# Seven block products a step in both attention halves, and head weights multiplied in plain float32, in a decoder layer kernel

## The diff under test

Both halves use one step function, `slot`, with seven block products a step. In the first half the summed weights are thus needed as soon as they are made: TensorE waits for their low parts before it uses them, and ScalarE (`keep`), GpSimd (`add`, `value_sums`) and VectorE (`add_product`, `value_sums`) do in the first half what they did in the second alone. The block that only the eight-product form needs (heads 0, columns 1 of a pair) isn't cut into high and low parts any more, and `t4` lies with the other weights. The product of `w_uv` and `w_out` is one plain float32 matmul straight from the buffer that the DMA fills; the cuts into high and low parts on ScalarE and GpSimd (`cut_half`) are gone.

```diff
-            def absorb_half(m, s, n, i, use, taken):
-                pe.wait_ge(w_lo_done, cuts(m, s, n))
-                pe.wait_ge(q_taken, taken)
-                low = ring_low[i]
-                three_passes(pe, qbank[use % 2][:], uv_hi[:], low[:, 0:DV], proj_hi[:],
-                             low[:, DV + n * CH:DV + (n + 1) * CH], True, True).then_inc(ab_mm, 1)
+            def absorb_half(m, s, kind, n, i, use, taken=None):
+                if n:
+                    pe.wait_ge(ql_out, latents(m, s))
+                else:
+                    at = absorbed(kind, s)[3]
+                    pe.wait_ge(ring_in[i], 16 * (ITEMS // 2 * m + (AHEAD + at) // 2 + 1))
+                    pe.wait_ge(q_taken, taken)
+                pe.matmul(qbank[use % 2][:], ring[i][:, 0:DV], ring[i][:, DV + n * CH:DV + (n + 1) * CH],
+                          start=True, stop=True).then_inc(ab_mm, 1)
...
-            def output(m, s, bl):
-                pair, _ = place(s)
-                for n in range(2):
-                    pe.wait_ge(added, 4 * (STEPS * m + s) + 2 * bl + n + 1)
-                    for h in range(PAIR):
-                        at, weight = VALUE_OF[bl][h], wvo[pair][block_of(h, n)]
-                        ins = three_passes(pe, outb[n][:], val_hi[s % 2][:, at], val_lo[s % 2][:, at],
-                                           weight[:, 0], weight[:, 1], h == 0, h == PAIR - 1)
-                    ins.then_inc(out_ready, 1)
...
+            def weights_made(m, s, kind, op):
+                if kind in ("full", "switch") and s in (0, 2):
+                    pe.wait_ge(made_lo, cut_made(m, place(s)[0], op))
...
-            def slot_first(m, s, end, kind, first):
-                use = USE[kind]
+            def slot(m, s, end, kind, first):
+                use, part = USE[kind], absorbed(kind, s)
+                sooner = s in ROPE_AT and kind in ("full", "switch") and not opens(m, s, 1)
                 next_scores(m, s, end, kind, first)
-                output(m, s, 0)
-                next_latent(m, s, end, kind, first)
-                values(m, s + 1, group_of(kind, s + 1))
-                part = absorbed(kind, s)
-                if part and part[0] == "B":
-                    absorb_half(m, s, 0, (AHEAD + part[3]) % 2, use[s] + 1, first + use[s])
-                output(m, s, 1)
-                if s in ROPE_AT:
-                    next_rope(m, s, kind, first)
+                product_1(m, s, kind, first)
+                product_2(m, s)
+                if s + 1 < end:
+                    values(m, s + 1, group_of(kind, s + 1))
+                else:
+                    cross_turn(1)
+                product_6(m, s, kind)
+                next_latent(m, s, end, kind, first, range(QT - 1))
+                if is_late(m, s):
...
+                else:
+                    product_5(m, s, kind)
+                    product_7(m, s, kind)
+                    next_latent(m, s, end, kind, first, range(QT - 1, QT))
+                    if part and part[0] == "B":
+                        absorb_half(m, s, kind, 0, (AHEAD + part[3]) % 2, use[s] + 1, first + use[s])
+                    if sooner:
+                        next_rope(m, s, kind, first, (0,))
+                    product_3(m, s)
+                    product_4(m, s, kind)
+                if s in ROPE_AT and end > STEPS:
+                    next_rope(m, s, kind, first, (1,) if sooner else (0, 1))
                 if part:
...
-                        absorb_half(m, s, 1, i, bank_use + 1, first + bank_use)
+                        absorb_half(m, s, kind, 1, i, bank_use + 1)
...
     ScalarE:
-            def cut_half(n, i, part):
-                act.wait_ge(ab_mm, part + n)
-                if n == 0:
-                    act.activation(uv_hi[:], ring[i][:, 0:DV], ACT.Copy)
-                act.activation(proj_hi[:], ring[i][:, DV + n * CH:DV + (n + 1) * CH], ACT.Copy).then_inc(w_hi_done, 1)
...
+            def slot(m, s, end, kind, first):
...
+                keep(m, s, group, "P1")
+                keep(m, s, group, "P2")
+                if opens(m, s):
+                    rope(0, 1)
+                if s + 1 < end:
+                    direct_values(m, s + 1)
...
     GpSimd:
-            def cut_half(m, s, n, i):
-                pool.wait_ge(w_hi_done, cuts_high(m, s, n))
-                low = ring_low[i]
-                if n == 0:
-                    pool.tensor_tensor(low[:, 0:DV], ring[i][:, 0:DV], as_f32(uv_hi[:]), ALU.subtract)
-                cols = slice(DV + n * CH, DV + (n + 1) * CH)
-                pool.tensor_tensor(low[:, cols], ring[i][:, cols], as_f32(proj_hi[:]), ALU.subtract).then_inc(w_lo_done, 1)
...
+                add(m, s, group, 0)
...
+                add(m, s, group, 1)
...
+                if of:
+                    make_low(m + of[0], of[1], LOWS[:2] if s == 1 and not opens(m, s, 1) else LOWS[:1])
...
     VectorE:
+            def sum_heads(q, p, use):
+                whole, count = made_whole[p], first_made(q, p)
+                left, right = qbank[use % 2][:], qbank[(use + 1) % 2][:]
+                dve.tensor_tensor(whole["t2"], right, whole["t1"], ALU.subtract).then_inc(made, 1)
+                dve.tensor_tensor(whole["t3"], right, whole["t3"], ALU.subtract).then_inc(made, 1)
+                dve.wait_ge(made, count + 2)
+                dve.tensor_tensor(whole["t4"], left, whole["t2"], ALU.subtract).then_inc(made, 1)
+                dve.wait_ge(made, count + 4)
                 dve.sem_inc(q_taken, 2)
...
+            def slot(m, s, end, kind, first):
...
+                if of := making(kind, s):
+                    sum_heads(m + of[0], of[1], use[s - 1] + 1)
+                    add_product(m, s, group, "P6", 1, 0)
+                if s + 2 < end:
+                    largest(m, s + 2)
...
+                if s + 1 < end:
+                    direct_values(m, s + 1)
+                if of:
+                    add_product(m, s, group, "P5", 1, 1)
+                    add_product(m, s, group, "P7", 1, 1)
+                if s + 1 < end and not late:
+                    value_sums(m, s + 1)
+                if not of:
+                    add_product(m, s, group, "P5", 1, 1)
...
```

More of the change, by code:

```diff
@@ L669, in wvo_of @@
                 return wvo_d[q][:, p, 2 * CH * first:2 * CH * (first + n)]
[L671 to L675, removed]
             def store_wvo(q, p):
-                sp.wait_ge(made_lo, (len(MADE) - 1) * (2 * q + p + 1))
-                for j in (1, 0):
+                sp.wait_ge(made_lo, first_made(q, p) + len(MADE))
+                for j in range(3):
                     sp.dma_start(wvo_of(q, p, j), as_f32(wvo_runs[p][j][:]).rearrange("p o a n -> p (o a n)")).then_inc(
@@ L914, in _ @@
             full_quad(0)
-            with sp.Fori(1, QUADS - 1) as q:
+            with sp.Fori(1, QUADS - 2) as q:
                 full_quad(q)
+            full_quad(QUADS - 2, then_later=True)
             switch_quad(QUADS - 1)
@@ L1267, in out_free, with product_1 @@
                 return adds_later(m, s) - ADDS + 1 + list(before).index(name) - STAGED
-            def product_1(m, s):
+            def weights_made(m, s, kind, op):
+                if kind in ("full", "switch") and s in (0, 2):
+                    pe.wait_ge(made_lo, cut_made(m, place(s)[0], op))
+            def product_1(m, s, kind, first):
                 pair, _ = place(s)
-                if s in (0, 2):
+                if kind in ("full", "switch"):
+                    pe.wait_ge(q_taken, first + (USE[kind][0] + 3 if pair else -3))
+                elif s in (0, 2):
                     pe.wait_ge(wvo_in[pair], 16 * len(RUNS[pair]) * (m - QUADS + 1))
@@ L1373, in next_latent, with next_rope @@
                     latent(u, s % 2, use[s], first + use[s] - 1, ks)
-            def next_rope(m, s, kind, first):
+            def next_rope(m, s, kind, first, halves):
                 use = USE[kind]
@@ L1382, in next_rope @@
                         pe.wait_ge(cq_in[ROPE_AT[s]], 16)
-                rope(ROPE_AT[s], use[s] + 1, first + use[s])
-            def slot_first(m, s, end, kind, first):
-                use = USE[kind]
-                next_scores(m, s, end, kind, first)
-                pair, _ = place(s)
-                pe.wait_ge(q_taken, first + (use[0] + 3 if pair else -3))
-                output(m, s, 0)
-                next_latent(m, s, end, kind, first)
-                values(m, s + 1, group_of(kind, s + 1))
-                part = absorbed(kind, s)
-                if part and part[0] == "B":
-                    absorb_half(m, s, 0, (AHEAD + part[3]) % 2, use[s] + 1, first + use[s])
-                output(m, s, 1)
-                if s in ROPE_AT:
-                    next_rope(m, s, kind, first)
+                for half in halves:
+                    rope_half(ROPE_AT[s], half, use[s] + 1 + half, first + use[s] + half)
+            def slot(m, s, end, kind, first):
```

(154 more changed lines are left out.)

290 lines of the change are left out of this document (98 added, 192 removed).

## The program it belongs to

```python
c_q = hidden @ w_q_down                         # 384 wide
c_kv = hidden @ w_kv_down                       # 128 wide
q_lat = einsum('bhsd,hdr->bhsr', q_nope, w_uk)
scores = (q_lat @ c_kv.T + q_rope @ k_rope.T) / sqrt(192)
probs = softmax(where(causal, scores, min))
out_lat = einsum('bhst,btr->bhsr', probs, c_kv)
out = einsum('bhsr,hdr->bhsd', out_lat, w_uv)   # then joined over heads
x = x + out @ w_out                             # 4096 -> 1024
...
```

## The kernel as it stood

| | |
|---|---|
| time, median of 3 runs | 1969.47 us (1968.48 to 1969.69) |
| the profiled execution's own time | 1969.31 us |
| its span in the profile | 1967.5 us |
| TensorE busy | 1955.3 us (99%) |
| VectorE (DVE) busy | 1456.9 us (74%) |
| ScalarE (ACT) busy | 1033.6 us (53%) |
| GpSimd (POOL) busy | 807.4 us (41%) |
| DMA | 393.12 MB, mean 200 GB/s |
| share of TensorE in the chain that ended last | 87% |

### Profiler output for the unedited kernel

One profiled execution on the slowest core, in us unless ns is written; L12 is line 12 of the kernel. 1 busy time (PEld: TensorE's weight loads), 2 busy tenths in 40 slices (PEclk: granted clock), 3 DMA queues, 4 the chain that ended last, 5 costly groups with the idle time before them and its releaser, 6 DMA issues.

```text
span 1967.5 us, 31709 instructions
## 1 busy us (share of the span) xinstructions
PE 1955.3 (99%) x10240; PEld 1653.5 (84%) x10240; DVE 1456.9 (74%) x2414; ACT 1033.6 (53%) x2408; POOL 807.4 (41%) x699
## 2 busy tenths in 40 slices
PE   9999999999999999999999999999999999999999
PEld 7887888888888888888888888888888777888887
DVE  6867666666666666667777777777778889896676
ACT  5454545454445454534555555555556557776441
POOL 5445435353534343533656555565565511000000
DMA  9838363636363636469455462644628277456644
GB/s 357 318 104 294 137 236 132 240 126 242 123 249 118 252 115 256 159 249 341 167 206 167 154 228 75 224 155 156 229 84 300 73 256 263 190 214 234 247 150 172
DMA packets 88615, 393.12 MB, mean 200 GB/s; under 512 B 9696, under 2 KB 10208, under 8 KB 69472
## 3 DMA queue, kind: packets, MB, share of 16 engines
q1 hardware_dynamic: 88544, 392.21, 56.5%
HBM read 236.46 MB, written 155.71 MB: 199 GB/s over the span
## 4 chain that ended last, share of the span: by engine, by line
PE 87%; DVE 4%; DMA 1%; issue 0%; ACT 0%; POOL 0%; DVEq 0%; ACTq 0%
PE at_qbank L57 7%; PE at_qbank L56 7%; PE at_qbank L55 7%; PE at_out L55 6%; PE at_out L57 6%; PE at_out L56 6%; PE at_score L1211 6%; PE at_out L1258 5%; PE at_out L1262 5%; PE at_out L1259 5%; PE at_score L1202 3%; PE at_turned L1223 3%; PE at_qbank L1563 2%; PE at_score L1563 2%; PE at_out L1563 2%; PE at_value L56 2%
## 5 line engine op out<-in xcount | busy, mean ns | idle before, releaser
L1733 ACT ACTIVATE at_probs<-at_probs,at_row_stats 128x128 f32<-128x128 f32 x512 | 198.6, 389 | 168.3 <-DVE at_row_stats L2506 168.3
L2549 DVE TENSOR_TENSOR at_acc<-at_out,at_acc 128x512 f32<-128x512 f32 x320 | 219.5, 690 | 58.7 <-PE at_out L1262 58.3
L2165 POOL TENSOR_TENSOR at_probs<-at_probs,at_row_stats 128x512 f32<-128x512 f32 x128 | 133.6, 1044 | 279.6 <-DVE at_row_stats L2511 279.6
L1739 ACT ACTIVATE at_pT_hi<-at_turned 128x512 fp32r<-128x512 f32 x128 | 76.5, 598 | 285.6 <-PE at_turned L1223 285.6
L55 PE MATMUL at_out<-at_wvo,at_val_hi 128*128 128x512 f32 x512 | 207.5, 405 | 1.9 <-DVE at_acc L2557 1.9
L2204 POOL TENSOR_TENSOR at_acc<-at_stage,at_acc 128x512 f32<-128x512 f32 x128 | 166.0, 1297 | 95.2 <-ACT at_stage L1709 89.6
L57 PE MATMUL at_out<-at_wvo,at_val_lo 128*128 128x512 f32 x512 | 200.2, 391 | 0.0
L56 PE MATMUL at_out<-at_wvo,at_val_hi 128*128 128x512 f32 x512 | 199.9, 390 | 0.0
L2557 DVE TENSOR_TENSOR at_acc<-at_out,at_acc 128x512 f32<-128x512 f32 x256 | 175.4, 685 | 30.2 <-PE at_out L57 28.1
L1258 PE MATMUL at_out<-at_wvo,at_val_hi 128*128 128x512 f32 x448 | 183.0, 409 | 2.2 <-POOL at_val_lo L2192 0.8
L1259 PE MATMUL at_out<-at_wvo,at_val_hi 128*128 128x512 f32 x448 | 175.1, 391 | 0.0
(11 more groups left out here) (301 smaller groups left out, 5258.1 us busy)
## 6 DMA issues: line engine op xcount, KB each, us to landing
parts_d<-at_rope_tmp SPq DMA_DIRECT2D x32, 1024.0 KB, 6.1
at_qrope<-parts_d SPq DMA_DIRECT2D x128, 256.0 KB, 5.3
wvo_d<-at_wvo SPq DMA_DIRECT2D x16, 2048.0 KB, 11.1
at_wvo<-wvo_d SPq DMA_DIRECT2D x16, 2048.0 KB, 8.2
ff_w_d<-ff_w SPq DMA_DIRECT2D x21, 1024.0 KB, 5.0
ff_w<-ff_w_d SPq DMA_DIRECT2D x21, 1024.0 KB, 4.8
ab_raw<-in_w_heads SPq DMA_DIRECT2D x32, 576.0 KB, 8.5
wvo_d<-at_wvo SPq DMA_DIRECT2D x16, 1024.0 KB, 6.7
```

The source lines that it names most:

```text
L1733: ins = act.activation(probs[i][:, j, :], probs[i][:, j, :], ACT.Exp, bias=nmax[i][:, j:j + 1], accum_out=sums[i][:, j:j + 1])
L2165: pool.tensor_tensor(probs[i][:], probs[i][:], rsum[i].unsqueeze(2).to_broadcast([P, PARTS, SEQ]), ALU.mult).then_inc(probs_ready, 1)
L2549: dve.tensor_tensor(at, outb[FACTORS[name][2]][:], at, ALU.add).then_inc(added, 1)
```

## Timing with the edit

The kernel now needs 1.5% less time.

The changed kernel takes 1939.48 us (median of 4 runs, 1938.2 to 1940.07) against 1969.36 us for the kernel before measured beside it: 29.9 us less, ratio 0.9848 with a 95% interval of 0.9831 to 0.9865. The forecast was 1938 us.

The account below looks back on a forecast made before the run. TensorE was taken to bound both halves of the attention. Dropped matmuls (-44.2 us) and plain float32 products (+9.9) sum to about -34 us; with 3 us allowed for stalls, 1938 us was predicted, range 1931 to 1953.

Parts of the forecast that it names:

- The main cause: First half of the attention: 64 steps each drop three 128x512 matmuls, 192 at 0.23 us, for -44.2 us.
- The price of the plain float32 product: First half: 58 head-weight halves turn from three matmuls (0.69 us) into one plain float32 product (0.86), +9.9 us.
- The load on the other engines: First-half steps: VectorE gets about 1.5 us x 64 = +96, less one low part per pair of heads, making about 612 us.
- 3 us of stalls: Allowance for steps that also take or sum heads, with VectorE close to TensorE's time and one operand waiting for just-finished work.
- the relief of GpSimd: First half: GpSimd loses the head-weight cuts but gets two additions and a value sum a step; no time given.
- The way to the other side: In-order VectorE and GpSimd queues hold product banks, over 0.6 us in each of 64 steps: 1976 us; slower had chance 0.05.

## Review

### Why the prediction was right, and where its small terms lay elsewhere

The forecast was 1938 us (1931 to 1953) for a kernel that took 1939.48, where the one before took 1969.36.

- **The main cause.** In both kernels TensorE is busy for over 99% of the first half of the attention at full clock, so a matmul pass costs its own issue time. The forecast took 44.2 us off for the dropped block product, three 128x512 passes in each of 64 steps. Steps without head work got 0.69 us shorter, which is three passes of 0.228 us. With three passes a step put back into the changed kernel it took 1977.49 us, 38.0 more. That is what seven block products instead of eight gain: 43.7 us of issue (192 passes of 0.228), less 2.8 us in the first half and 3.0 behind it.

- **The price of the plain float32 product** was forecast at 0.86 us against 0.69 for three fp32r passes, 9.9 us for 58 of them, from the one place in the kernel before that had such products. With the plain products alone the kernel took 1978.65 us, 9.0 above the kernel before, and each step with a head grew by 0.34 to 0.35 us. The first two steps of that kernel got 1.4 us shorter together, which covers the 0.9 us between 9.9 and 9.0. The Trainium skill, in FP8 and Floating Point Precision under TensorE Precision Notes, says that true FP32 takes four passes through the array; the trace agrees nearly, as 0.86 us is 3.8 times the 0.228 of an fp32r pass. The kernel's own scheme of high and low parts needs three.

- **The sum.** From the kernel before to the changed one there are three steps: the plain products alone, +9.0; the seven-product form's work for the other engines with TensorE's passes unchanged, -1.2 (1978.65 to 1977.49 us, not clear of the runs' spread); three passes a step less, -38.0. They add up to the whole by construction, since each starts where the one ahead ends; 0.3 us are left because the kernel before was measured twice (1969.65 and 1969.36). What they show is the middle one: the added work on VectorE, ScalarE and GpSimd cost nothing measurable while TensorE had as many passes as before.

- **The load on the other engines** was forecast at about 612 us for VectorE in a first half of some 739; it came to 599 of 739, 81%. So its busy time rose by 75 us and not by 88. The durations of its instructions do rise by some 86, but they overlap. The forecast put 3 us of stalls into the steps that also make head weights. This is the term that was misplaced. The two steps that end a quad took 11.10 us, which is the old 11.44 less 0.68 for three passes and plus 0.34 for two plain products, with nothing left for a stall; the two behind them have some 0.05 us each. What was given back instead, against the kernel before with the opening waits that it had itself, was some 1.5 us in the first half (its first steps, and the first two of each quad), 2.0 us in the first step of the second half, where TensorE stood still for 1.76 us until a transfer of head weights landed, and 1.0 us over 60 steps of the second half. The forecast never looked at the transfers at the switch between the halves. That its 3 us came near these 4.5 is luck in part. With the accumulator rows loaded behind the head weights instead of ahead of them, that step fell from 11.39 to 9.38 us, which shows where the wait came from.

- **The second part of the change was undervalued,** the head weights as plain products. The forecast counted the plain products as a cost and named the relief of GpSimd in half a sentence. With the seven block products and the old cut head weights, which TensorE alone would do 9.6 us faster, the kernel took 1983.88 us: 44 us slower than the changed kernel and 14 slower than before. TensorE then waited 37.9 us for operands that GpSimd cut, and lost an estimated 10 us more to a lower clock behind such waits. With a head's two halves set further apart and GpSimd's cut moved up in its queue it took 1964.3 us, with 27.4 us of such waits. So the plain products, at 9 to 10 us of TensorE's time, saved 34 to 54 us of waits and lowered clock in the two orders that were run, a net 25 to 44 us. In the kernel with eight products the same cuts had cost TensorE a wait of 0.2 us. It is not shown that no order of the cuts could do as well; one would have to clear the steps in which GpSimd also makes summed weights and cuts for the next quad.

- **The way to the other side** that the forecast named, in-order queues that hold TensorE up in crowded steps and a time of 1976 us, did not happen in the changed kernel. Something like it did happen with the old cut head weights put back (1983.88 us), and there not because a product bank was held but because an operand came late. The Trainium skill, in the GPSIMD Engine Reference under Elementwise — side-by-side cycle accounting, has GpSimd 1.96 times slower than VectorE at a tensor add of 2048 float32 values a partition. The trace nearly agrees, with 1300 against 690 ns, 1.88 times, for an accumulation of 128x512. A cut of 128x512 took GpSimd 1.29 us, with ScalarE's 0.63 for the high part ahead of it. Together that is longer than the 1.4 us of the six passes that lay between a head's two halves with the cuts simply put back.

### What to carry to other kernels

Where one engine is busy without a gap at full clock, price a change by the step between starts of its instructions, not by their durations, and compare step lengths of the two traces: a step that changes by exactly the passes it lost holds no hidden wait. A form that costs the bound engine a little but needs no preparation by other engines can be what makes a second, larger saving possible, so try the two parts apart before calling either a gain or a loss. When a stage gets shorter, look at the transfers issued near its end: here the time from issue to first use fell from 21.6 to some 18 us, and TensorE came to wait.

### What the runs showed of the hardware

- A wait of TensorE can cost more than its length. In the kernel with the cuts back, a wait of 2.45 us ended at 542.84, and from 544 to 546 us the granted clock was 0.50 (1.2 GHz), with passes 0.43 us apart instead of 0.23. But its eight waits of 2.19 to 2.52 us did not all end so: five were followed by some 3 to 5 us at 0.50, and three, of 2.44 and 2.52 us, by a clock of 1.00 (2.4 GHz). With the halves set apart, eight waits of 1.48 to 1.80 us were each followed by a clock of 1.00, and one of 3.36 us by 0.50. So what decides it is not shown, and among waits near 2.4 us their length does not. The profiled execution with the cuts back has a mean clock of 0.995 over 1981.7 us, from which some 10 us of lost TensorE time are estimated, beside 37.9 us of waits; with the halves set apart it is 0.999. Two windows behind waits of nearly the same length in the kernel with the cuts back, with their head:

```profile
core 0: us, PE busy (x) PEld busy (x) DVE busy (x) ACT busy (x) POOL busy (x), PEclk, DMA share, GB/s
444.00:446.00 2.00, 2.00 (x9) 1.81 (x9) 0.61 (x1) 0.60 (x1) 2.00 (x3) 0.50 0.08 5
742.00:744.00 2.00, 2.00 (x18) 1.92 (x18) 0.69 (x1) 1.20 (x3) 2.00 (x3) 1.00 0.29 31
```

- Behind a plain float32 product the profile records the next matmul's start 0.40 us too early and its duration that much too long (0.80 instead of 0.39). Read prices from the start after it.
- 60 steps of the second half took 0.016 us more each (9.376 instead of 9.36 for the common kind) in the changed kernel, in the one with the loads swapped and in the one with the cuts back and a head's halves set apart. They did not in those with three passes more or with the cuts simply put back, though TensorE's instructions in that half are the same. What causes it stays open; it makes 1.0 us.
